# Six small fp32 products of a recurrent step stream their eight columns eight times over

### Which function is being tuned?

```python
def step(h, x_t):                                   # h: 8 x 128
    hid = jnp.broadcast_to(h[:, None, :], (Bn, Sn, Hn))
    combined = jnp.concatenate([hid, enc_hiddens], axis=2)
    score = jnp.tanh(jnp.einsum('bsk,kh->bsh', combined, W_att))
    score = jnp.einsum('bsh,h->bs', score, V_att[:, 0])
    attn = jax.nn.softmax(score, axis=-1)
    context = jnp.einsum('bs,bsh->bh', attn, enc_hiddens)
    inp = jnp.concatenate([x_t, context], axis=1)
    gz, gr, gh = jnp.split(inp @ Wi + b, 3, axis=1)
    rz, rr, rh = jnp.split(h @ Uh, 3, axis=1)
    z = jax.nn.sigmoid(gz + rz)
    r = jax.nn.sigmoid(gr + rr)
    hh = jnp.tanh(gh + r * rh)
    h_new = z * h + (1.0 - z) * hh
    return (h_new, h_new)
_, outs = jax.lax.scan(step, last_hidden, jnp.swapaxes(dec_seq, 0, 1))   # 256 steps
```

### What was edited?

Six products of each step get 64 columns in place of 8: the two that add the input's share of the reset and update gates (`input_part`), the first half of the query (`wa_half`), and the three products of the new state (`uh`). The moving operand is the same 128 x 8 block, read eight times through a broadcast access pattern, and the output takes 64 columns of the bank, of which the readers still read the first 8. Weights, waits, order and dummy products stay as they are. The second half of the query (`part`) and the first step's query keep 8 columns.

```diff
+                def eight_times(cols):
+                    return cols.unsqueeze(1).to_broadcast([P, B, B])
...
                     def input_part(gate, bank, s):
-                        pe.matmul(psum[:, bank, 0:B], cst["ident"][:], gx(gate, s), start=True, stop=False)
+                        pe.matmul(psum[:, bank, 0:B * B], cst["ident"][:], eight_times(gx(gate, s)), start=True, stop=False)
...
                             pe.wait_ge(sig["kept_part_ready"], s)
-                            pe.matmul(psum[:, 0, 0:B], wa_half[:], zh[:], start=True, stop=False)
+                            pe.matmul(psum[:, 0, 0:B * B], wa_half[:], eight_times(zh[:]), start=True, stop=False)
                             keep_busy(3, 256)
                             pe.wait_ge(sig["new_part_ready"], s)
                             pe.matmul(psum[:, 0, 0:B], wa[:, 0, :], part[:], start=False, stop=True)\
                                 .then_inc(sig["query_ready"], 1)
                             keep_busy(3, 256)
                             pe.wait_ge(sig["state_ready"], s)
-                        pe.matmul(psum[:, 7, 0:B], uh[:, 2, :], hs, start=True, stop=True)\
+                        pe.matmul(psum[:, 7, 0:B * B], uh[:, 2, :], eight_times(hs), start=True, stop=True)\
                           .then_inc(sig["state_products_ready"], 1)
-                        pe.matmul(psum[:, 5, 0:B], uh[:, 1, :], hs, start=False, stop=False)
-                        pe.matmul(psum[:, 4, 0:B], uh[:, 0, :], hs, start=False, stop=False)
+                        pe.matmul(psum[:, 5, 0:B * B], uh[:, 1, :], eight_times(hs), start=False, stop=False)
+                        pe.matmul(psum[:, 4, 0:B * B], uh[:, 0, :], eight_times(hs), start=False, stop=False)
                         keep_busy(3, 448, 2)
```

### What does the profiler show before the change?

The page is one execution under the profiler, slowest core; times in us unless marked ns, Lnnn a source line. Parts: engine busy times, 40 slices in busy tenths (PEclk is TensorE's granted clock), DMA queues, the critical chain, the costliest instruction groups (busy, mean ns, idle before and its releaser), DMA issues. The chain is left out here.

```text
span 5723.7 us, 114464 instructions
## 1 busy us (share of the span) xinstructions
PE 4830.9 (84%) x46091; PEld 3112.9 (54%) x46383; DVE 2904.1 (51%) x9766; ACT 2083.3 (36%) x4120; POOL 574.5 (10%) x1302
## 2 busy tenths in 40 slices
PE   4489999999999997488988988889869897788784
PEld 3256666666666665355555555555534574565563
DVE  5634444444444444276776676767636423334343
ACT  2223222222222222166666666665634332222121
POOL 3300000000000001211111111111110000000000
PEclk6689988899989997699999999999979998888796
DMA  0010000000000001200000000000010001000000
GB/s 24 3 36 2 2 2 2 2 2 2 2 2 2 2 2 41 61 9 4 9 4 9 4 9 4 4 6 1 1 38 1 1 1 42 1 1 1 1 1 9
DMA packets 32296, 49.52 MB, mean 9 GB/s; under 512 B 8244, under 2 KB 23638, under 8 KB 31136
## 3 DMA queue, kind: packets, MB, share of 16 engines
q1 hardware_dynamic: 28448, 38.27, 2.1%
q10 hardware_dynamic: 2304, 2.11, 0.1%
q0 software_dynamic: 1024, 1.78, 0.1%
HBM read 37.72 MB, written 4.19 MB: 7 GB/s over the span
## 5 line engine op out<-in xcount | busy, mean ns | idle before, releaser
L1157 PE MATMUL psum<-g_still,ident_bf 128*128 128x512 bf16 (+6 forms) x3128 | 951.1, 352 | 76.5 <-issue 74.5
L2286 DVE TENSOR_REDUCE l_m<-psum 128x2 bf16<-128x512 f32 x768 | 504.1, 692 | 156.2 <-PE psum L1891 154.1
L1157 PEld LDWEIGHTS psum<-g_still,ident_bf 128*128 128x128 bf16 x3388 | 411.2, 139 | 145.9 <-issue 87.8
L2162 ACT ACTIVATE l_probs<-psum,l_mcol 128x1024 f32<-128x1024 f32 x384 | 406.3, 1109 | 163.3 <-PE psum L1929 163.3
L1891 PE MATMUL psum<-l_kb,l_qmb 32*128 32x256 bf16 x1536 | 297.0, 274 | 55.1 <-DVE l_m L2286 51.2
L1237 ACT ACTIVATE g_th<-g_pre 128x256 f32<-128x256 f32 x512 | 191.7, 417 | 353.2 <-DVE g_pre L1270 353.2
L1929 PE MATMUL psum<-l_qm,l_keys 32*128 32x256 f32 x3072 | 269.3, 424 | 13.3 <-issue 13.3
L1270 DVE TENSOR_TENSOR g_pre<-g_encp,psum 128x256 f32<-128x256 f32 x512 | 192.8, 418 | 172.3 <-PE psum L1188 123.5
L2173 ACT COPY l_heads_out<-psum 128x256 f32<-128x256 f32 (+1 forms) x292 | 130.0, 445 | 373.5 <-PE psum L1955 190.0
L1955 PE MATMUL psum<-l_probs,l_v 128*32 128x256 f32 x3072 | 224.3, 413 | 46.6 <-DVE l_o L2326 29.1
L2286 DVE TENSOR_REDUCE l_cm<-psum 128x4 bf16<-128x256 f32 x400 | 166.1, 428 | 180.0 <-PE psum L1891 179.8
(11 more groups left out here) (565 smaller groups left out, 10043.9 us busy)
## 6 DMA issues: line engine op xcount, KB each, us to landing
s_w<-in_S_w SPq DMA_DIRECT2D x16, 256.0 KB, 5.3
f_w<-in_F_w SPq DMA_DIRECT2D x2, 2048.0 KB, 10.6
l_wf<-in_L_W SPq DMA_DIRECT2D x6, 576.0 KB, 3.7
l_w<-in_L_W SPq DMA_DIRECT2D x1, 3072.0 KB, 10.8
l_nw<-in_L_nw SPq DMA_DIRECT2D x1, 2304.0 KB, 7.9
l_wc<-in_L_W SPq DMA_DIRECT2D x6, 384.0 KB, 3.0
h_w<-in_H_W ACTq DMA_DIRECT2D x16, 129.0 KB, 3.0
h_w<-in_H_W SPq DMA_DIRECT2D x16, 129.0 KB, 3.0
```

Of the source, the lines that this page charges most:

```text
L1157: pe.matmul(psum[:, bank, 0:cols], cst["ident_bf"][:], still[:, 0:cols], start=True, stop=True)
L2162: act.activation(probs[:, u % 2, chunk, :].rearrange("p (g n) -> p g n", g=GROUP), psum[:, 0:GROUP, S * chunk:S * chunk + S], ACT.Exp, bia ...
L2286: dve.tensor_reduce(place, psum[:, c.bank(("max", u, g)), 0:x.tiles * x.width] .rearrange("p (t k) -> p t k", t=x.tiles), AX.X, ALU.min)\
```

### How fast was the old version?

| | before |
|---|---|
| median time | 5717.27 us |
| the profiled execution's own time | 5725.5 us |
| its span | 5723.7 us |
| mean granted TensorE clock over the span | 0.882 |
| granted clock from 450 to 2250 us, in stretches of 150 us | 0.85 to 0.93 |
| TensorE busy over the span, matmuls | 4830.9 us (84%) |
| dummy products (L1157) | 951.1 us, 352 ns each |

### Did it help?

Change in run time: -2.3%.

The median went from 5713.88 us (four runs) to 5577.02 us (four runs, 5574.09 to 5591.69): 136.9 us less. The ratio, estimated from all the runs and not from the two medians, is 0.9769, with a 95% interval of 0.9744 to 0.9793.

What follows compares the result with a forecast made beforehand. The prediction took the recurrence as one dependent chain whose step time TensorE's clock decides. From 5717 us it took off 125 us for clock regained and added 10 us for the columns: about 5602 us, range 5560 to 5705.

Steps and rivals of the forecast that it cites:

- The place: Thin part of the step, before the fall: small products stream only 8 columns per weight load; the change adds columns there.
- The stake: Recurrence: steps average 6.90 us, 0.58 us above 6.32 at full clock; over 256 steps the low clock costs about 148 us.
- The step that was off: Recurrence: clock falls become rare but do not vanish; 80 to 90% of 148 us, say 125 us, comes back.
- The columns' cost: Widened products: 64 columns run under the next weight load; only a product's last pass shows, 0.04 us per step, 10 us.
- The way to a slower kernel: Recurrence chain: columns neither hold the clock nor hide under loads, adding 70 us, 5787 us; slower by over 0.3%: 0.12.

### Why was the prediction right, and where its sizes were off?

It forecast 5602 us, with a range of 5560 to 5705 us; measured were 5577.02 us.

- **The main cause: TensorE's clock no longer falls in the recurrence, because the thin stretch of each step got more columns.** The thin stretch runs from the turned context to the state products: ten fp32 products, for each of which TensorE loads 128 columns of weights to stream 8, with five dummy products between them. The rich part of the step has the scores, the long dummy products and the context. Before, the clock fell to 1.2 GHz 91 times in the recurrence, all but three times just behind the three state products, and a step with a fall took 7.67 us in place of 6.32 us. After, it fell three times, at the changes of pass. The recurrence was granted 0.90 before and 0.99 after, and shrank from 1790.3 to 1656.4 us. With 64 columns in only the two input parts and the first query half it kept a step of 6.33 us and took 5582.31 us; with 8 columns and a step lengthened to 6.37 us it took 5707.37 us, as before. With 8 columns in the six products and 1344 dummy columns of zeros put behind them, the recurrence was granted 0.99 too, at 5613.91 us. So columns in this stretch did it, whatever the kind of product, and not the step's length.
- **The place was argued rightly, from a single fall.** The prediction put the fall down to the thin part of the step and expected columns to help there. With the change in place and 1344 dummy columns taken out of the rich part, the clock held, at 5576.19 us, with no more columns in a step than before the change. With 8 columns in the six products and 2368 dummy columns added to the rich part, falls came about every fourth step, at 0.94 and 5931.90 us. A run with 1344 dummy columns added to the rich part met few falls (0.98, a step of 6.88 us), which looked as if the place did not matter; with still more of them the clock fell more often again, 67 times against 14. Why that one run met so few stays open.
- **The stake was sized well.** The prediction put the low clock at 148 us, from the spacing of three passes (454.5 us). It took 13 us of each for the change of pass and showed no trace line for that; the kernel after leaves 419.3 - 64 x 6.36 = 12.3 us for it. The recurrence gave 133.9 us, and the dearer step took back 0.04 x 256 = 10 us, so 144 us came from the clock. The last pass had lost less than the three that were averaged: it gave back 27.2 us, the others 35.2 us each.
- **The step that was off: how much of it comes back.** The prediction said that the falls become rare and do not vanish, 80 to 90%, 125 us. Within the passes they vanished, and 144 us came back: in the second pass every stretch of 6.5 us from 870 to 1266 us was granted 1.00. This is most of the 25 us between 5602 and 5577.
- **The columns' cost was right, 10 us forecast and 10 us measured.** The weight loads of the three state products start 0.21 and 0.23 us apart before and after. Only behind the last of them does it show: the next weight load starts 0.17 us behind that product's in place of 0.14 us, and the step grew by 0.04 us. The Trainium skill, page "TensorE: Matmul & The Clock Gate", section "Step-by-step: what each phase is for", says that the next tile's weights load while this tile's product runs; these spacings agree.
- **The way to a slower kernel did not come.** It needed both that the added columns do not hold the clock and that they show at 92 ns on three products of the chain, 0.28 us a step; the clock held, and 0.04 us showed.

### What carries over to other kernels?

In a chain of small products that each load 128 columns of weights, look at the granted clock by short stretches and at what stands ahead of each fall; TensorE's busy share does not tell, and neither does a mean over the stage. Here 56 more columns in each of six products whose weight load is longer than their stream cost 0.04 us a step, and they were worth most in the stretch that ends in the fall. When an experiment with the clock also changes the length of the loop's step, take a second one with another length before reading it.

### What was not expected of the hardware?

- In the kernel before, the clock fell while TensorE counted as busy for 3.33 of 3.40 us. With the change in place and 1344 dummy columns taken out, it held at 1.00 with half a microsecond of idle time in each step.
- With 8 columns in the six products and nothing added behind them, how often the clock fell did not go steadily with the length of the step or with the dummy columns added elsewhere: the recurrence was granted 0.90 at a step of 6.32 us, 0.91 at 6.37 us, 0.98 at 6.88 us and 0.94 at 7.31 us. By which rule was not settled here.
- 1344 dummy columns behind the six products cost 6.47 - 6.32 = 0.15 us a step, and the same number behind the scores 6.88 - 6.32 = 0.56 us. This fits that most of the first ran under the weight loads of the products behind them, which no run shows by itself.
- Once the thin stretch was filled, 1344 of the 1536 dummy columns behind the scores could go at no change of time (5576.19 us).
